# Graph attention on one core: gathers paced by TensorE's steps, masks made in small pieces, and one report per step from a TensorE drain

## The diff under test

There are three parts. First, the ring of gathered rows shrinks from 24 units to 20, and GpSimd may gather for step g once TensorE has finished step g-3, told by a new semaphore `done`. Second, `diff`, the mask of rows and targets, is made for each step just ahead of its use, with four small instructions, instead of for eight units in one. Third, TensorE ends each step with a `drain` that raises `done`; where VectorE, ScalarE and SyncE waited for a semaphore of TensorE's work, they wait, up to step 196, for `done` to reach their own step's number. Scores are copied, maximised and exponentiated one step later than before, and so are the sums and the accumulation.

```diff
-ROWS = 24
+ROWS = 20
...
+    def after(eng, i, semaphore, value):
+        if i > NO:
+            hold(eng, semaphore, value)
+        elif i > seen.get(eng, 0):
+            seen[eng] = i
+            eng.wait_ge(done, i)
...
-                if u >= ROWS and u % M == 0:
-                    pool.wait_ge(sums_ready, behind_of(min(u + M - 1, NU - 1) - ROWS) + 1)
+                if u >= 3 * M and u % M == 0:
+                    pool.wait_ge(done, u // M - 2)
...
-                old = behind(i - 5)
+                old = behind(i - 6)
                 if old:
-                    pe.wait_ge(wgt_ready, i - 4)
-                    hold(pe, added, i - 5)
+                    pe.wait_ge(wgt_ready, i - 5)
+                    hold(pe, added, i - 6)
...
+                if i < NO:
+                    pe.drain().then_inc(done, 1)
...
             def relu(u):
-                act.wait_ge(z_ready, u + 1)
-                hold(act, score_ready, u // M)
+                after(act, u // M + 1, z_ready, u + 1)
+                after(act, u // M + 1, score_ready, u // M)
...
-                old = behind(i - 4)
+                old = behind(i - 5)
                 if old:
-                    act.wait_ge(ex_turned, i - 3)
-                    hold(act, sums_ready, i - 5)
+                    after(act, i, ex_turned, i - 4)
+                    after(act, i, sums_ready, i - 6)
...
-            def differ(c):
-                o = c % 2 * HALF
-                n = min(HALF, NU - c * HALF)
-                v.tensor_tensor(diff[:, o * K:(o + n) * K, :],
-                                s["row_no"][:, :].unsqueeze(1).to_broadcast([P, n * K, HW]),
-                                row_bc(s["cyc_t"][:, c * HALF * K:(c * HALF + n) * K], HW), ALU.not_equal
-                                ).then_inc(diff_ready, 1)
+            def differ(g):
+                for u in of_step(g):
+                    for t in range(K):
+                        m = v.tensor_scalar(diff[:, u % (2 * M) * K + t, :], s["row_no"][:, :],
+                                            s["cyc_t"][:, u * K + t:u * K + t + 1], None, ALU.not_equal)
+                m.then_inc(diff_ready, 1)
...
             for i in range(END):
-                old, here = behind(i - 6), slots
+                old, here = behind(i - 7), slots
                 if old:
-                    v.wait_ge(sums_ready, i - 5)
-                    hold(v, added, i - 6)
+                    after(v, i, sums_ready, i - 6)
+                    hold(v, added, i - 7)
...
-                if of_step(i - 2):
-                    lowest(i - 2)
+                if of_step(i - 3):
+                    lowest(i - 3)
                 if of_step(i):
                     bases(i)
...
                 if of_step(i + 1):
-                    hold(v, z_ready, (i - 1) * M + M)
+                    after(v, i, z_ready, (i - 1) * M + M)
                     one_hot(i + 1)
+                    hold(v, base_ready, i)
+                    differ(i + 1)
```

More of the change, by code:

```diff
@@ L770, in node_step @@
 def node_step(t):
-    return min(behind_of(t * TILE + 20), NO - 1) + 8
+    return min(behind_of(t * TILE + 20), NO - 1) + 9
 def edge_pass(nc, sb, sem, ps, wts, s, layer):
@@ L783, in edge_pass @@
     oh_ready = sem("oh_ready")
+    done = sem("done")
     z_ready = sem("z_ready")
@@ L864, in edge_pass @@
     lz = sb("lz", [P, M, H * UE], F32)
-    diff = sb("diff", [P, RING * K, HW], BF16)
+    diff = sb("diff", [P, 2 * M * K, HW], BF16)
     base = sb("base", [P, 2 * M, K * H, W], F32)
@@ L918, in edge_pass @@
         split = two("split", [3, HD], BF16)
-    HALF = RING // 2
     STEPS = NO + 7
     END = node_step(NT - 1) + 19
+    seen = {}
+    def after(eng, i, semaphore, value):
[4 more added lines that the diff above has]
+            eng.wait_ge(done, i)
     def scores(g):
@@ L969, in rels @@
                 c = i % RING // RELS
-                hold(sp, z_ready, i + RELS - RING)
+                hold(sp, done, (i + RELS - RING - 1) // M + 1)
                 sp.dma_start(relb[:, RELS * c:RELS * c + n, :].rearrange("p k e -> p (k e)"),
@@ L977, in ranges @@
                     x = sp.value_load(s["tab_x"][0:1, u:u + 1], min_val=0, max_val=3 * S * (NP // S - 2))
-                    hold(sp, z_ready, u - 4 * M + 1)
+                    hold(sp, done, u // M - 3)
                     sp.dma_start(xrw[:, place(u), :], s["xr_splits"][layer][bass.ds(x, 3 * W), :]
@@ L1152, in _ @@
                         project(i * M + j)
-                    old = behind(i - 3)
+                    old = behind(i - 4)
                     if j == 0 and old:
-                        pe.wait_ge(ex_ready, i - 2)
-                        hold(pe, wgt_ready, i - 3)
+                        pe.wait_ge(ex_ready, i - 3)
+                        hold(pe, wgt_ready, i - 4)
                         for u in old:
@@ L1184, in _ @@
                 for t in nodes(i, 6):
-                    act.wait_ge(xn2_turned, t + 1)
-                    hold(act, up_ready, t - 1)
+                    after(act, i, xn2_turned, t + 1)
+                    after(act, i, up_ready, t - 1)
                     act.activation(h2[t % 2][:, :], bank(t)[:, 0:P], ACT.Identity, bias=w["gcol"][:, 3:4],
@@ L1190, in _ @@
                     if not last:
-                        act.wait_ge(xn1_turned, t + 1)
-                        hold(act, next_proj, t - 1)
+                        after(act, i, xn1_turned, t + 1)
+                        after(act, i, next_proj, t - 1)
                         act.activation(h1[t % 2][:, :], bank(t)[:, 0:P], ACT.Identity, bias=wn["gcol"][:, 1:2],
@@ L1195, in _ @@
                 for t in nodes(i, 2):
-                    act.wait_ge(an_turned, t + 1)
-                    hold(act, proj_ready, t - 1)
+                    after(act, i, an_turned, t + 1)
+                    after(act, i, proj_ready, t - 1)
                     for h in range(H):
@@ L1223, in _ @@
                 for t in nodes(i, 7):
-                    act.wait_ge(up_ready, t + 1)
+                    after(act, i, up_ready, t + 1)
                     hold(act, gelu_ready, t - 1)
@@ L1232, in _ @@
                     act.activation(am2[:, :], am[t % 2][:, :], ACT.Square).then_inc(sq_ready, 1)
-                new = of_step(i - 1)
+                new = of_step(i - 2)
                 if new:
@@ L1236, in _ @@
                     n = len(new)
-                    act.wait_ge(score_ready, i)
-                    hold(act, ex_ready, i - 3)
-                    act.copy(hold_s[:, o:o + n, :].rearrange("p u c -> p (u c)"), scores(i - 1)[:, 0:n * P]
+                    after(act, i, score_ready, i - 1)
+                    hold(act, ex_ready, i - 4)
+                    act.copy(hold_s[:, o:o + n, :].rearrange("p u c -> p (u c)"), scores(i - 2)[:, 0:n * P]
                              ).then_inc(held, 1)
-                old = behind(i - 2)
+                old = behind(i - 3)
                 for u in old:
-                    act.wait_ge(max_ready, i - 1)
-                    hold(act, ex_turned, i - 3)
+                    act.wait_ge(max_ready, i - 2)
+                    after(act, i, ex_turned, i - 4)
                     m = act.activation(ex[:, (u + 1) % (2 * M), :], hold_s[:, place(u), :], ACT.Exp,
@@ L1250, in _ @@
                     act.wait_ge(added, min(behind_of(t * TILE + 20), NO - 1) + 1)
-                    hold(act, comb_ready, t - 1)
+                    after(act, i, comb_ready, t - 1)
                     o = act.value_load(s["tab_s"][0:1, t:t + 1], min_val=0, max_val=SLOTS - 8)
@@ L1334, in bases @@
                     v.wait_ge(rows_in[u % ROWS], (u // ROWS + 1) * (16 * K))
-                    v.wait_ge(diff_ready, u // HALF + 1)
-                    hold(v, score_ready, i - 1)
-                    o = u % RING * K
+                    v.wait_ge(diff_ready, i + 1)
+                    after(v, i, score_ready, i - 1)
+                    o = u % (2 * M) * K
                     m = v.scalar_tensor_tensor(base[:, u % (2 * M), :, :],
@@ L1426, in _ @@
                     c = bank(t)[:, 0:H * (D + 1)].rearrange("p (h c) -> p h c", h=H)
-                    v.wait_ge(comb_ready, t + 1)
+                    after(v, i, comb_ready, t + 1)
                     v.tensor_scalar(rden[t % 2][:, :, :], c[:, :, D:D + 1], 1e-16, None, ALU.add).then_inc(den_ready, 1)
@@ L1431, in _ @@
                     v.wait_ge(inv_ready, t + 1)
-                    hold(v, an_turned, t - 1)
+                    after(v, i, an_turned, t - 1)
                     v.tensor_tensor(an[t % 2][:, :, :], c[:, :, 0:D], rden[t % 2][:, :, :].to_broadcast([P, H, D]),
@@ L1436, in _ @@
                     c = col2(t)
-                    v.wait_ge(proj_ready, t + 1)
+                    after(v, i, proj_ready, t + 1)
                     v.tensor_tensor(y1[:, :], bank(t)[:, 0:D], w["pb_row"][:, :], ALU.add).then_inc(y_ready, 1)
@@ L1447, in _ @@
                     c = col1(t)
```

(25 more changed lines are left out.)

## The program it belongs to

```
xl = (h @ Wl + bl).reshape(n, HEADS, DIM)
xr = (h @ Wr + br).reshape(n, HEADS, DIM)
e = jax.nn.leaky_relu(xl[src] + xr[dst], NEG_SLOPE)
score = jnp.einsum('ehd,hd->eh', e, att)
smax = jax.ops.segment_max(score, dst, num_segments=n)
ex = jnp.exp(score - smax[dst])
denom = jax.ops.segment_sum(ex, dst, num_segments=n)
alpha = ex / (denom[dst] + 1e-16)
out = jax.ops.segment_sum(xl[src] * alpha[..., None], dst, num_segments=n)
x = x + (out + gat_b) @ proj_W + proj_b
x = x + gelu(layer_norm(x) @ W1 + b1) @ W2 + b2
```

## Where the time went without the edit

| | before |
|---|---|
| median of the timed runs | 2316.15 us |
| profiled execution, and its span | 2320.63 us, 2318.9 us |
| TensorE busy | 1829.4 us (79%) |
| VectorE busy | 1666.5 us (72%) |
| ScalarE busy | 1340.8 us (58%) |
| GpSimd busy | 1610.3 us (69%) |
| mean granted TensorE clock | 0.926 |

### Its profile

One profiled execution on the slowest core, in us unless ns is written; L12 is line 12 of the kernel. 1 busy time (PEld: TensorE's weight loads), 2 busy tenths in 40 slices (PEclk: granted clock), 3 DMA queues, 4 the chain that ended last, 5 costly groups with the idle time before them and its releaser, 6 DMA issues. The chain is left out here.

```text
span 2318.9 us, 75334 instructions
## 1 busy us (share of the span) xinstructions
PE 1829.4 (79%) x22500; PEld 1289.4 (56%) x22500; DVE 1666.5 (72%) x6686; ACT 1340.8 (58%) x3455; POOL 1610.3 (69%) x1656
## 2 busy tenths in 40 slices
PE   1558888888888888887864788888888888888884
PEld 1135566566566565665642565666656656566653
DVE  6746777777777777777754677777777777777774
ACT  2434665665666666656652456666566565666654
POOL 1577777777777777777705777777777777777750
PEclk6879999999999999999976899999999999999996
DMA  2555555555555555555504555555555555555530
GB/s 57 172 141 146 145 148 145 156 150 151 155 150 152 152 146 157 151 147 152 137 22 113 143 143 146 155 147 151 147 145 153 144 152 144 148 157 146 150 105 9
DMA packets 227668, 320.57 MB, mean 138 GB/s; under 512 B 47889, under 2 KB 157574, under 8 KB 227270
## 3 DMA queue, kind: packets, MB, share of 16 engines
q0 software_dynamic: 75072, 208.30, 34.5%
q1 hardware_dynamic: 152198, 107.47, 15.8%
HBM read 295.61 MB, written 19.99 MB: 136 GB/s over the span
## 5 line engine op out<-in xcount | busy, mean ns | idle before, releaser
L957 POOL DMA_INDIRECT rows<-table,src_t x1564 | 1563.1, 999 | 483.0 <-issue 472.2
L1074 PE MATMUL psum<-ident,rows 128*128 128x128 f32 x3128 | 532.5, 295 | 64.6 <-DMA rows<-table,src_t 63.8
L1239 ACT COPY hold_s<-psum 128x256 f32<-128x256 f32 x392 | 145.6, 371 | 756.5 <-PE psum L1058 754.9
L1168 ACT ACTIVATE lz<-psum 128x512 f32<-128x512 f32 x782 | 466.0, 596 | 74.4 <-PE psum L1077 73.9
L1143 PE MATMUL psum<-rows,wgt 128*32 128x129 f32 x6256 | 263.2, 286 | 288.8 <-DVE acc L1417 253.8
L1074 PEld LDWEIGHTS psum<-ident,rows 128*128 128x128 f32 x3128 | 352.5, 147 | 220.1 <-issue 138.8
L1417 DVE SCALAR_TENSOR_TENSOR acc<-acc,keep,psum 128x129 f32 x782 | 271.8, 348 | 279.0 <-issue 208.6
L1143 PEld LDWEIGHTS psum<-rows,wgt 128*32 128x32 f32 x6256 | 161.2, 111 | 377.3 <-issue 260.8
L1058 PE MATMUL psum<-lz,att_w 128*32 128x128 f32 x6256 | 345.3, 294 | 0.0
L1077 PE MATMUL psum<-oh,xrw 96*128 96x256 bf16 x1564 | 313.3, 282 | 0.0
L1338 DVE SCALAR_TENSOR_TENSOR base<-diff,rows 128x128 f32<-128x128 bf16 x782 | 204.1, 290 | 129.7 <-DMA rows<-table,src_t 119.2
(11 more groups left out here) (252 smaller groups left out, 2107.2 us busy)
## 6 DMA issues: line engine op xcount, KB each, us to landing
xrw<-xr_split SPq DMA_DIRECT2D x782, 48.0 KB
relb<-rel_d SPq DMA_DIRECT2D x194, 192.0 KB
rows<-table,src_t POOLq DMA_INDIRECT x1564
xr_split<-split SPq DMA_DIRECT2D x50, 192.0 KB, 2.1
table<-row SPq DMA_DIRECT2D x50, 130.0 KB
x_mid<-x SPq DMA_DIRECT2D x25, 64.0 KB
xo<-x_mid SPq DMA_DIRECT2D x25, 64.0 KB
xo<-in_x_dram SPq DMA_DIRECT2D x24, 64.0 KB
```

The source lines that it names most:

```text
L957: pool.indirect_dma_start(rows[:, u % ROWS, t, :, :].rearrange("p h c -> p (h c)"), None, s["tables"][layer][0:NP, :], bass.IndirectOffset ...
L1074: pe.matmul(z[:, o:o + P], rows[:, u % ROWS, t, h, 0:D], s["ident"][:, :], is_transpose=True, start=(h == 0 and t == 0), stop=False, skip_ ...
L1168: act.activation(lz[:, u % M, :], ps[u % M][:, :], ACT.Relu).then_inc(lz_ready, 1)
```

## A guess before measuring

The loop of TensorE and VectorE, 5.7 us a step, was to replace GpSimd's 5.15 us as the bound: 0.55 us times 392 steps is 216 us, taking 2316 to about 2530 us, range 2400 to 2660 us.

## Timing with the edit

The kernel now needs 8.4% more time.

The changed kernel took 2509.75 us (median of 10 runs, 2496.72 to 2519.48) against 2313.68 us for the kernel before in the same comparison: the ratio is 1.0844, with a 95% interval of 1.0818 to 1.0871. It is slower by 196 us, 0.50 us in each of the 392 steps.

A forecast was written before the change was run, and what follows sets the result against it.

The forecast's parts named there:

- GpSimd bounds the kernel before: Edge passes before the change: GpSimd's four gathers, with issue between them, set the step at 5.15 us.
- The accumulation behind the report of the whole step: VectorE's additions start only after TensorE's step drains; TensorE's next sums wait for them, a loop of 5.7 us.
- The size of the gap, 1.3 us: TensorE's stand in every step: drain and report 0.3 us, two additions 0.86 us, release 0.15 us.
- The 0.3 us for the drain and its report: End of TensorE's step: estimated time for the drain and its report, 0.3 us, which no row has.
- The step of 5.7 us: Loop of TensorE and VectorE: 5.6 us plus 0.1 us for late VectorE, replacing GpSimd's 5.15 us.
- 216 us: Loss over the edge passes: 0.55 us a step times 392 steps.
- the prediction's two further terms for node work: About 0.1 us less for node work ahead of TensorE's sums; 0.1 us more where it makes VectorE late.
- No loss from the pacing: GpSimd's gathers paced by step g-3: about two steps of lead left, nothing counted.
- The small masks help GpSimd by 0.15 us a step: GpSimd's gathers undisturbed take 0.95 us each, four 5.0 us, 0.15 us less a step.
- the prediction's other outcome: Drain nearly free, TensorE's waits hidden: loop under 5.0 us, GpSimd bounds, about 2260 us; faster by over 2% had 0.10.

## Looking back

### Why the prediction was right

The kernel became 196 us slower (2313.7 to 2509.8 us) mainly because VectorE's accumulation now waits for the end of TensorE's whole step, which a drain reports, while TensorE's next step begins with sums that wait for this accumulation. TensorE stands idle there for 1.20 us in the mean step (469.2 us in all), against 0.74 us before (288.8 us). The prediction had this mechanism; parts of its size are off, and its number is better than its account.

- **GpSimd bounds the kernel before; four gathers make a step of 5.15 us.** Right, as far as the traces tell. With every wait of VectorE and ScalarE turned back to a single piece of work, and the drain, the pacing and the small masks kept, the kernel took 2296.7 us, and GpSimd was again idle almost only between its own issues (117.9 of 120.4 us in 500 us).
- **The accumulation behind the report of the whole step becomes the loop that sets the end.** Right, and this is the main cause. With only VectorE's accumulation turned back to its own sums the changed kernel took 2365.4 us instead of 2509.8 us. The kernel before with a drain per step and only this wait moved behind it took 2434.4 us instead of 2314.8 us, its time in the same comparison. So taking the wait away gives back 144 us, and it alone makes 120 us, of a loss of 196 us.
- **The size of the gap, 1.3 us.** A little too large: one turn of the loop shows 1.21 us and the mean of all steps is 469.2 / 392 = 1.20 us. The turn is made up of 0.21 us from the last matmul to the first addition, 0.85 us of additions and 0.15 us to the sums. The 0.3 us for the drain and its report, for which the kernel before had no row, are 0.21 us, and most of that is the report: without the drain, with the step's last matmul raising the semaphore, it was 0.17 us (1540.28 to 1540.45), the mean gap was no shorter (473.1 / 392 = 1.21 us), and the kernel took 2498.4 us. The Trainium skill, "TensorE: Matmul & The Clock Gate", section "The mechanism", says that matmuls finish in the order of their issue, so that one increment on the last of them is enough. The kernel without the drain is built on this; no run here shows the order itself.
- **The step of 5.7 us.** A little too long: it was 5.56 us from 1400 to 1900 us (90 steps), so the loss was 196 us and not 216 us. In this stretch TensorE worked 394.04 / 90 = 4.38 us a step, as predicted, and stood 103.0 / 90 = 1.14 us before the sums. The 0.16 us between this and the 1.3 us account for the excess; the prediction's two further terms for node work, 0.1 us less and 0.1 us more, cancel.
- **No loss from the pacing.** Right: the kernel with all waits of VectorE and ScalarE turned back keeps the pacing and is not slower than the kernel before. In the changed kernel TensorE waits 47.1 us for gathered rows, against 63.8 us before:

```profile
L1085 PE MATMUL psum<-ident,rows 128*128 128x128 f32 x3128 | 528.2, 293 | 47.1 <-DMA rows<-table,src_t 47.1
```

```profile
L1074 PE MATMUL psum<-ident,rows 128*128 128x128 f32 x3128 | 532.5, 295 | 64.6 <-DMA rows<-table,src_t 63.8
```

- **The small masks help GpSimd by 0.15 us a step, were it still the bound.** The direction was right and the size too large: with all waits of VectorE and ScalarE turned back, four gathers and their issue take 4 x (380.1 + 120.4) / 395 = 5.07 us, against 4 x (382.9 + 118.5) / 389 = 5.16 us before, 0.09 us less. The kernel gained 18 us (2296.7 against 2314.8 us), where the prediction's other outcome, 2260 us, had 56 us. Which of the masks, the pacing and the longer pipeline the gain belongs to was not tried.
- **The other outcome: with a drain that is nearly free, the loop stays under 5.0 us.** Its condition was nearly met and the loop did not get short, as 0.85 us of the gap are the additions and not the drain.
- **What the prediction left out.** The report also delays VectorE's other work, that on nodes above all. Where the accumulation no longer waits for it, VectorE's other waits cost 64 us (2361.0 us with the accumulation and ScalarE turned back, 2296.7 us with all). VectorE's waits at the first operations of node work are 67 us longer there; that it is these two, and not another of VectorE's waits, is read from the trace only. Where the accumulation waits for the report first, all later waits of VectorE in the same step are met already.
- **What stays open.** The accumulation alone behind the report, in the kernel before, costs 120 us and not the 216 us that the prediction had for it; the changed kernel takes 75 us more than that. That 2530 us lies so near to 2510 us is in this part luck. ScalarE's waits are not the reason for the 75 us (turned back under the report: 2506.8 us), nor the small masks (large ones again: 2499.9 us), nor the drain, which both kernels have. The two profiled spans differ by 58 us (2492.7 and 2434.7 us). TensorE's idle time before the sums is 35 us longer (469.2 against 434.7 us) and its busy time 31 us longer (1844.0 against 1813.5 us), and the granted clock is lower (0.943 against 0.959). The pacing and the longer pipeline were not taken out under the report, and what lowers the clock was not isolated.

### What to carry to other kernels

Where an engine opens its step with work that needs another engine's answer, it should not make that engine wait until its own step is over. Report the piece as soon as it is done: with a whole-step report the first engine stands idle for the full answer time in every step (here 1.2 us of 5.6 us, by which the step grew from 5.15 us, as it had slack before). Before merging semaphores, ask for each waiter what the report's issuer does next; ScalarE could wait for the end of the step at no cost that showed, VectorE's accumulation could not. Work outside the loop on an engine that waits in it is nearly free: here 168 us of mask work less on VectorE went with 10 us.

### What the runs showed of the hardware

A drain on TensorE is cheap: 392 of them went with 2509.75 instead of 2498.4 us, 0.03 us each, and the intervals of the two ratios just overlap. TensorE's idle time before its sums was no longer with the drain (469.2 us) than without it (473.1 us).

A gather's issue on GpSimd takes 0.95 us undisturbed and much longer when it starts within the large mask, as the timeline of the kernel before shows:

```profile
506.91 0.95 POOL L957 DMA_INDIRECT rows<-table,src_t  x1 [0.30 <-issue]
...
507.79 1.23 DVE L1293 TENSOR_TENSOR diff<-row_no,cyc_t 128x1024 bf16<-128x1024 f32 x1
...
508.16 1.68 POOL L957 DMA_INDIRECT rows<-table,src_t  x1 [0.30 <-issue]
...
510.14 0.95 POOL L957 DMA_INDIRECT rows<-table,src_t  x1 [0.30 <-issue]
```

The gather that starts within the mask takes 0.73 us more. The one at 506.91, already under way when the mask starts, takes its 0.95 us. The other gathers beside a mask from 1300 to 2200 us go the same way. The 29 that started over 0.1 us into a mask took 1.01 to 1.92 us, each 0.81 to 0.83 us more than what was left of the mask. The 36 that overlap a mask otherwise took 0.94 or 0.95 us. The Trainium skill, "GPSIMD Engine Reference", section "Specifications", says that GpSimd shares its interfaces to SBUF with VectorE and that instructions with two SBUF inputs contend with it; the mask has two, and the trace agrees, though only for gathers that start within it. With the small masks, which have a column as their second operand, and all waits turned back, the mean gather took 0.962 us against 0.984 us before (1400 to 1900 us). The price is VectorE's: 288.0 us of masks instead of 120.4 us.
